# Three projection passes (keys, queries, values) in place of keys and values tile by tile, with the first unit's maxima moved among the values

**Profiler page.** The page is one execution under the profiler, slowest core; times in us unless marked ns, Lnnn a source line. Parts: engine busy times, 40 slices in busy tenths (PEclk is TensorE's granted clock), DMA queues, the critical chain, the costliest instruction groups (busy, mean ns, idle before and its releaser), DMA issues. The chain is left out here.

```text
span 2265.0 us, 26177 instructions
## 1 busy us (share of the span) xinstructions
PE 2173.0 (96%) x10022; PEld 1777.1 (78%) x10022; DVE 1192.2 (53%) x1514; ACT 1123.3 (50%) x1419; POOL 761.7 (34%) x364
## 2 busy tenths in 40 slices
PE   7999999999999988899999999999999998988789
PEld 5888888888888877688888888888888886766567
DVE  5322222222222256767667776666766767545654
ACT  4111111111111144488877778888787776432643
POOL 0100000000000001266666666666666666300000
PEclk9999999999999999899999999999999999999899
DMA  7343434343434377304021221304031221284232
GB/s 242 93 139 93 139 93 139 93 139 93 139 93 121 110 258 268 146 10 177 19 109 78 82 114 40 156 10 177 19 119 68 81 103 40 72 300 147 77 69 93
DMA packets 207609, 258.02 MB, mean 114 GB/s; under 512 B 24577, under 2 KB 166145, under 8 KB 200353
## 3 DMA queue, kind: packets, MB, share of 16 engines
q1 hardware_dynamic: 207520, 256.85, 34.1%
HBM read 167.69 MB, written 89.13 MB: 113 GB/s over the span
## 5 line engine op out<-in xcount | busy, mean ns | idle before, releaser
L997 POOL TENSOR_TENSOR probs_sums<-probs_sums,probs_copies 128x1024 f32<-128x1024 f32 x256 | 620.6, 2424 | 383.6 <-ACT probs_copies L1132 350.6
L1160 DVE TENSOR_REDUCE chunk_max<-psum 128x1 f32<-128x512 f32 (+1 forms) x544 | 366.1, 685 | 261.5 <-PE psum L1014 261.5
L1071 PE MATMUL psum<-probs_part,values 128*128 128x512 f32 x1632 | 434.6, 394 | 0.0
L1119 ACT ACTIVATE psum<-psum 128x1024 f32<-128x1024 f32 x326 | 277.6, 866 | 239.8 <-PE psum L1056 239.7
L426 PE MATMUL psum<-wk_part,key_rowsT_part 128*128 128x512 f32 x1632 | 382.1, 393 | 9.9 <-DVE wk_part L622 9.9
L426 PEld LDWEIGHTS psum<-wk_part,key_rowsT_part 128*128 128x128 f32 x1632 | 305.9, 189 | 72.6 <-issue 9.9
L1071 PEld LDWEIGHTS psum<-probs_part,values 128*128 128x128 f32 x1632 | 304.5, 188 | 68.0 <-issue 7.2
L1193 DVE TENSOR_TENSOR probs_part<-psum,probs_part 128x1024 fp32r<-128x1024 f32 x326 | 333.9, 1038 | 32.7 <-ACT probs_part L1139 32.6
L401 POOL TENSOR_TENSOR rms_small<-rms_small,minus_half 128x8 f32<-128x8 f32 x42 | 68.8, 1637 | 816.6 <-DVE rms_small L642 816.6
L1052 PE MATMUL psum<-queries,keysT_hi 128*128 128x512 f32 x1088 | 337.8, 392 | 4.4 <-DVE chunk_max L1160 2.2
L1139 ACT ACTIVATE probs_part<-psum 128x1024 fp32r<-128x1024 f32 x326 | 281.7, 885 | 0.4
(11 more groups left out here) (174 smaller groups left out, 2007.6 us busy)
## 6 DMA issues: line engine op xcount, KB each, us to landing
k_scratch<-q_part SPq DMA_DIRECT2D x68, 512.0 KB, 6.0
values<-v_scratch SPq DMA_DIRECT2D x8, 2304.0 KB, 8.6
v_scratch<-w_raw SPq DMA_DIRECT2D x34, 512.0 KB, 4.6
v_scratch<-v_out SPq DMA_DIRECT2D x34, 512.0 KB, 3.4
keysT_hi<-k_scratch SPq DMA_DIRECT2D x8, 2176.0 KB, 11.1
key_rows<-in_ctxT SPq DMA_DIRECT2D x32, 512.0 KB, 6.4
values<-v_scratch SPq DMA_DIRECT2D x8, 2048.0 KB, 9.1
wo_raw<-in_Wo SPq DMA_DIRECT2D x16, 1024.0 KB, 7.2
```

What stands on the lines that cost most here:

```text
L997: eng.tensor_tensor(sums[:, u % 2, :, :], sums[:, u % 2, :, :], copies[:, adds(u, s) % 2, :, :], ALU.add).then_inc(s_add, 1)
L1071: mm = eng.matmul(ps[:, O_BANK, :], values[:, v, 2 * s + t, :], probs[p][:, n % 3, t, :], start=(s == 0 and t == 0 and i == 0), stop=(s == ...
L1119: ins = eng.activation(ps[:, banks, :], ps[:, banks, :], ACT.Exp)
L1160: return eng.tensor_reduce(peaks[:, u % 2, c:c + count, chunk], ps[:, bank, :].rearrange("p (c n) -> p c n", c=count), AX.X, ALU.max)
```

**Old kernel.**

| what | value |
|---|---|
| median of 3 runs (lowest to highest) | 2262.28 us (2260.88 to 2268.5) |
| profiled execution, and its span | 2266.92 us, 2265.0 us |
| TensorE, VectorE, ScalarE, GpSimd busy | 96%, 53%, 50%, 34% |
| granted TensorE clock, mean | 0.98 of full speed |
| 80 to 790 us: TensorE busy, DMA share | 710.00 of 710.00 us, 0.39 |
| 820 to 890 us (queries): DMA share | 0.74 to 1.00 |
| a load of 512 KB of context rows, a store of 512 KB of keys: issue to landing, median | 6.4 us, 6.0 us |

**Computes.**

```python
kv = concatenate([context, latents], axis=1)          # (1, 4352, 1024)
q = rms_norm(heads(latents @ Wq), q_norm_w)           # 32 heads of 128
k = rms_norm(heads(kv @ Wk), k_norm_w)                #  8 heads of 128
v = heads(kv @ Wv)                                    #  8 heads of 128
probs = softmax(einsum('bhgqd,bhkd->bhgqk', q, k) / sqrt(128))
x = x + (probs @ v).reshape(...) @ Wo
```

**Change tried.** Keys of all 34 tiles first, then the queries, then the values of all tiles (latents first, then the context, whose rows are loaded and split a second time). Only Wk is loaded at the start; the first two chunks of Wq are loaded towards the end of the keys, Wv in two-piece steps during the queries. Turning a tile's keys comes one tile later, behind the next product. From the fourth value tile on, two of the 34 slots of the first unit's maxima are made with each tile, and the block of cross-attention has none of its own. The values lie in DRAM and in SBUF with high and low part side by side; the first 12 value tiles are loaded during the values.

```diff
@@ sync
             with eng.Fori(0, LAST) as i:
                 load(i + 1, 0)
-                store(i, 0)
+                store_keys(i, 0)
                 load(i + 1, 1)
-                store(i, 1)
...
+            load_query_weights(0)
+            store_keys(LAST, 0)
+            load_query_weights(1)
...
+            for c in range(4, Q_TILES):
+                store_queries(c - 4)
+                load_query_weights(c)
+                if c < 6:
+                    load_value_weights(2 * c - 4)
+                    load_value_weights(2 * c - 3)
...
+            for n in range(KEY_TILES):
+                store_values(n)
+                if n + 2 < CTX_TILES:
+                    load_again(n + 2)
...
@@ tensor
-                product(K_BANK, par, wk_piece, 0 if first else None).then_inc(s_k, 1)
-                wait(eng, s_vlo, t)
-                product(V_BANK, par, wv_piece, HID_TILES if first else None).then_inc(s_v, 1)
...
+            with eng.Fori(1, LAST) as i:
+                keys(i, 0)
+                turn_keys(i - 1, 1)
+                keys(i, 1)
+                turn_keys(i, 0)
+            keys(LAST, 0)
+            turn_keys(LAST - 1, 1)
+            turn_latents(0)
+            keys(LAST, 1)
+            turn_keys(LAST, 0)
+            turn_latents(1)
+            keys(LAST + 1, 0)
+            turn_keys(LAST, 1)
+            keys(LAST + 1, 1)
+            turn_keys(LAST + 1, 0)
...
+            def values(n):
+                if n >= 2:
+                    eng.wait_ge(s_lo, KEY_TILES + n - 1)
+                    eng.wait_ge(s_vlo, n - 1)
+                for k in range(HID_TILES):
+                    if k == HID_TILES // 2:
+                        first_maxima(n, 0)
+                    mm = product(value_bank(n), n % 2, k, s_wvlo if n == 0 else None)
+                mm.then_inc(s_v, 1)
+                first_maxima(n, 1)
...
+            queries(0, lambda: turn_keys(LAST + 1, 1))
+            queries(1)
+            turn_queries(0)
+            for c in range(2, Q_TILES - 1):
+                queries(c)
+                turn_queries(c - 1)
+            queries(Q_TILES - 1, lambda: turn_queries(Q_TILES - 2))
+            values(0)
+            turn_queries(Q_TILES - 1, LATENT_BANK)
+            for n in range(1, KEY_TILES):
+                values(n)
...
@@ vector, key loop
-                norm(i, 0)
-                split_rows(i, 0)
+                mean_squares(2 * i)
+                low_keys(i - 1, 1)
+                norm_keys(i, 0)
                 low(i + 1, 0)
...
@@ cross_attention, tensor
-            wait_unit(0)
-            for k in range(MAX_SLOTS):
-                wait(eng, s_fmax, k - 4)
-                maxima(0, k, k % 5).then_inc(s_first, 1)
```

More of the change, by code:

```diff
@@ L140, in __init__ @@
         self.s_qst = [core.sem(f"i_q_stored{n}") for n in range(2)]
+        self.s_vst = [core.sem(f"i_v_stored{n}") for n in range(2)]
         self.s_ost = core.sem("x_o_stored")
+        self.s_v = [core.sem(f"x_values_loaded{n}") for n in range(2)]
+        self.s_vfirst = core.sem("x_first_values_loaded")
+        self.s_first = core.sem("x_first_maxima_products")
+        self.s_fmax = core.sem("x_first_maxima")
+        self.s_max = core.sem("x_max")
+        self.s_spike = core.sem("x_minus_max_diagonal")
@@ new lines, in max_columns, with wait_unit, maxima @@
+    def max_columns(self, k):
+        if k < UNIT_TILES * MAX_CHUNKS:
+            return [(k // MAX_CHUNKS, k % MAX_CHUNKS, slice(0, BANK))]
+        k -= UNIT_TILES * MAX_CHUNKS
+        return [(2 * k + n, MAX_CHUNKS, slice(n * ROWS, (n + 1) * ROWS)) for n in range(2)]
+    def wait_unit(self, eng, u):
+        eng.wait_ge(self.s_q[u % 3], 16 * (u // 3 + 1))
+        if u % 2 == 0:
+            eng.wait_ge(self.s_khi[u // 2 % 2], 16 * (u // 4 + 1))
+    def maxima(self, eng, u, k, bank):
+        for c, chunk, at in self.max_columns(k):
+            width = at.stop - at.start
+            mm = eng.matmul(self.ps[:, bank, at], self.queries[:, u % 3, 0, c * P:(c + 1) * P],
+                            self.keysT_hi[u // 2 % 2][:, chunk * BANK:chunk * BANK + width], start=True, stop=True)
+        return mm
@@ new lines, in chunk_maximum, with minus_maxima @@
+    def chunk_maximum(self, eng, u, k, bank):
+        columns = self.max_columns(k)
+        c, chunk = columns[0][0:2]
+        count = len(columns)
+        return eng.tensor_reduce(self.peaks[:, u % 2, c:c + count, chunk],
+                                 self.ps[:, bank, :].rearrange("p (c n) -> p c n", c=count), AX.X, ALU.max)
+    def minus_maxima(self, eng, u):
+        shape = [P, UNIT_TILES, P]
+        eng.tensor_reduce(self.minus_max[:, u % 2, :], self.peaks[:, u % 2, :, :], AX.X, ALU.max,
+                          negate=True).then_inc(self.s_max, 1)
+        eng.wait_ge(self.s_max, u + 1)
+        eng.tensor_tensor(self.spike[:, u % 2, :, :], self.core.ident[:, :].unsqueeze(1).broadcast_to(shape),
+                          over_last(self.minus_max[:, u % 2, :], shape), ALU.mult).then_inc(self.s_spike, 1)
@@ new lines, in load_values, with load_first_values, load_early_values, load_late_values @@
+    def load_values(self, eng, v_scratch, j, at, loaded):
+        eng.dma_start(self.values[:, at, :, :].bitcast(F32), v_scratch[j, :, at, :, :]).then_inc(loaded, 16)
+    def load_first_values(self, eng, v_scratch):
+        self.load_values(eng, v_scratch, 0, slice(0, FIRST_TILES), self.s_vfirst)
+    def load_early_values(self, eng, v_scratch, j):
+        self.load_values(eng, v_scratch, j, slice(0 if j else FIRST_TILES, EARLY_TILES), self.s_v[0])
+    def load_late_values(self, eng, v_scratch, j):
+        self.load_values(eng, v_scratch, j, slice(EARLY_TILES, KEY_TILES), self.s_v[1])
@@ L245, in project_inputs @@
     s_rstd = core.sem("i_rstd_ready")
-    s_w = [core.sem(f"i_w_loaded{n}") for n in range(4)]
-    s_whi = core.sem("i_w_hi")
-    s_wlo = core.sem("i_w_lo")
+    s_wk = [core.sem(f"i_wk_loaded{n}") for n in range(4)]
+    s_wq = [core.sem(f"i_wq_loaded{n}") for n in range(4)]
+    s_wv = [core.sem(f"i_wv_loaded{n}") for n in range(2)]
+    s_wkhi = core.sem("i_wk_hi")
+    s_wklo = core.sem("i_wk_lo")
+    s_wqhi = core.sem("i_wq_hi")
+    s_wqlo = core.sem("i_wq_lo")
+    s_wvhi = core.sem("i_wv_hi")
+    s_wvlo = core.sem("i_wv_lo")
     s_rows = [core.sem(f"i_rows_loaded{n}") for n in range(2)]
@@ L270, in project_inputs, with wq_raw, wq_piece, by_tile @@
     s_kst = [core.sem(f"i_k_stored{n}") for n in range(2)]
[L271 to L279, removed]
+    s_vst, s_qst = shared.s_vst, shared.s_qst
+    def wq_raw(h):
+        return (w_raw, v_out)[h // 2][:, h % 2, :]
+    def wq_piece(m, par, h):
+        part = (wq_first, *wq_rest)[2 * m + h // 2]
+        return part[:, 2 * (h % 2):2 * (h % 2) + 2, par * BANK:(par + 1) * BANK]
+    def by_tile(raw):
+        return raw.rearrange("p (k n) -> p k n", n=BANK)
     def kT_out(m, par):
         return q_part[m][:, par, :, :].rearrange("p g r -> p (g r)")
[L285 to L301, removed]
+    def v_rows(par):
+        return (w_raw, v_out)[par][:, :, :].rearrange("p two n -> p (two n)").rearrange("p (h m d) -> p h m d", m=2, d=DIM)
+    def value_bank(n):
+        return ROW_BANKS[n % 2]
     with nc.Block() as block:
@@ L318, in load_q_weights, with load_again, load_key_weights @@
-            def load_q_weights(i, par):
-                c = 2 * i + par
+                load_tile(2 * i + par, par)
+            def load_again(t):
+                if t < 2:
+                    eng.wait_ge(s_qt, Q_TILES - 1 + t)
+                else:
+                    eng.wait_ge(s_lo, KEY_TILES + t - 1)
+                load_tile(t, t % 2)
+            def load_key_weights(k):
+                wait(eng, s_wklo, k - 3)
+                eng.dma_start(wq_raw(k % 4), a["Wk"][k * P:(k + 1) * P, :]).then_inc(s_wk[k % 4], 16)
@@ L334, in store, with load_value_weights, store_keys @@
+            def load_value_weights(k):
+                if k < 2:
+                    eng.wait_ge(s_kt, KEY_TILES)
+                else:
+                    eng.wait_ge(s_wvlo, k - 1)
+                eng.dma_start(k_out[:, k % 2, :], a["Wv"][k * P:(k + 1) * P, :]).then_inc(s_wv[k % 2], 16)
+            def store_keys(i, par):
                 t = 2 * i + par
[L335 to L338, removed]
@@ new lines, in _ @@
+            store_keys(LAST, 1)
+            store_keys(LAST + 1, 0)
+            load_query_weights(2)
+            store_keys(LAST + 1, 1)
+            load_value_weights(0)
+            load_value_weights(1)
+            load_query_weights(3)
+            load_value_weights(2)
+            load_value_weights(3)
+            for c in range(4, Q_TILES):
[4 more added lines that the diff above has]
+                    load_value_weights(2 * c - 3)
@@ L373, in _ @@
+            for c in range(Q_TILES - 4, Q_TILES - 1):
+                store_queries(c)
             for par in range(2):
```

(284 more changed lines are left out.)

332 lines of the change are left out of this document (120 added, 212 removed).

**Outcome.** New time over old: 1.0039, so close to no change.

The changed kernel takes 2274.43 us in the median of 14 runs (2271.68 to 2277.44); the kernel before took 2266.48 us in 14 runs beside them. The ratio is 1.0039, 95% interval 1.003 to 1.0047: 8 us slower, where 27 us less were forecast. The profiled execution has a span of 2272.7 us.

What follows compares the result with a forecast made beforehand. The prediction took TensorE to bound the kernel, with only gaps around the projections to move: 7 + 9 + 20 - 7 - 2 = 27 us off 2262.28, so 2235 us, range 2222 to 2254 us.

Steps and rivals of the forecast that it cites:

- What it can move are the gaps before, between and after the projections: Whole kernel: TensorE's products stay the same, so only gaps around the projections change; 27 us less in sum.
- Stalls of the key pass: Key pass: a row load queued behind two key stores lands at 10 to 11 us; 2 us lost in all.
- The strongest way to lose: Row loads miss their slack by 3 us on each key tile and the query pass starves for weights: 2275 us.
- Start: First two key tiles: with only the key weights loaded, the second tile follows the first; about 7 us saved.
- queries: Query pass: the first two chunks' weights are fetched while keys still run; about 9 us saved.
- boundary: Between projections and scores: the maxima products run among the values, a block change stays; about 20 us saved.
- normalization of the latents: After the last context tile's keys: no value product hides the latents' normalization; 6 to 8 us lost.

**Why the prediction was wrong.**

The main cause is two losses that the forecast had at nothing and at 2 us, and that together took back more than its gain of 27 us. Moved tile addresses slowed the matmuls of cross-attention, 20 us: with the old offsets restored by padding alone, the changed kernel took 2254.57 us for 2274.43. Row loads issued behind the key stores held up the key pass, 22 us: with these loads issued first alone, it took 2251.29 us. With both losses removed, and the passes, the layout and the maxima left as changed, the kernel took 2235.47 us, against 2264.11 for the kernel before beside it.

- **"What it can move are the gaps before, between and after the projections", so the later stages cost what they did.** This step failed: the cost of cross-attention was put at no change without a reason. The products are as many (10022 matmuls in both), but three tiles moved into the shared part pushed keysT_hi1, the values, the probabilities and ones_f32r 320 bytes modulo 512 away from their old offsets, and in cross-attention one matmul then starts 231.3 ns after the last instead of 227.0, with no wait and at the same granted clock of 1.00. Shown from both sides: 704 unused bytes that restore the offsets brought the changed kernel from 2274 to 2254.57 us, and 320 unused bytes put into the kernel before made it 2283.85 us for 2264.11.
- **Stalls of the key pass, counted as 2 us.** The mechanism was right, the size was not: 22 us. A tile's row load stands behind two key stores, and the stores wait for the turned keys. The chain was forecast as stores 4 us after the product's end, the load landing at 10 to 11, its split done at 12.7 and needed by the next product at 13.1. In the trace the stores are issued 4.0 us after it (202.15 to 206.17), ScalarE starts on the landed rows at 11.4 and VectorE ends the split at 13.8; the product starts at 13.9. A slack of 0.4 us, worked out from a sum with 1 us of doubt, was taken as nearly whole. The tile then loses about 0.9 us, every second time, and 0.25 us in between, 14 us in all. The other 8 us fall on four early tiles, where VectorE's row statistics of the latents lengthened the chain and one wait was 4.10 us; the forecast has no term for that. With the loads issued ahead of the key stores and nothing else changed, every tile took 11.8 us and the key pass was 22.0 us shorter.
- **The strongest way to lose** named the row loads, with a miss of 3 us on each tile and a query pass short of weights, at 2275 us. The time fits by chance: the tiles lost 0.8 us on the mean, the query pass ran without a gap, and the other half of the loss was the addresses.
- **Start, queries and boundary (7, 9 and 20 us saved), normalization of the latents (6 to 8 lost)** came nearly as forecast. The second tile's keys start at 25.04 us instead of 42.51, with a value product and a turn less before them (12.2 us of work), so the start saved 5 us and not 7; the second query chunk waits for nothing, the scores follow the values after 3.50 us, and the latents cost 7.7 us. With both losses removed the scores start at 900.29 us instead of 930.46.

The Trainium skill's page "DMA: Bandwidth & Descriptors", section "Queues, rings and completion order", says that the descriptors of one ring are consumed in order. The traces fit that: behind two key stores a row load landed 5.8 us after its issue, and ahead of them after 4.0 us. Of the 11.4 us from the product's end to the landed rows, 5.6 us lie ahead of the load's issue, which SyncE's program reaches only after the stores.

**What to carry to other kernels.**

After a change that adds or moves tiles, compare the start of one matmul with that of the next in stages that the change does not touch, and the busy time at an equal number of instructions: a loss there is no wait, and no view of waits shows it. Keep the offsets of tiles that a matmul loop uses together equal modulo 512 bytes, as a first try; a pad behind small tiles was enough here. No run moved all the tiles together, so whether their agreement counts or the offset itself is open. When a stage gets shorter, look for loads that stand in a queue behind a store which waits for the stage's own result, and issue them earlier: a slack of half a microsecond per tile is no slack.

**What the runs showed of the hardware.**

That 320 bytes of offset cost 1.9% of the matmul rate was not expected. The distance was 227.0 to 227.2 ns in the four traces with the old offsets modulo 512 and 230.9 to 231.3 ns in the four without. The slower distances repeat every four units of cross-attention: in the changed kernel a matmul with keysT_hi before one with keysT_lo has 234.5 ns in the 3rd and 7th unit and 229.3 in the 5th and 9th (means worked out from the record starts; 226.8 to 227.1 in these units before), as the buffers of keys, diagonal and maxima come round. So it goes by addresses and not by chance.

Which two accesses get in each other's way is not shown: the tiles that moved are read by TensorE and read or written by ScalarE, VectorE and GpSimd, and no run told these apart. The traces narrow it. Inside a run of six value matmuls both of TensorE's own tiles, values and probabilities, moved by the same amount, and from the second to the fifth the distance is 230.5 ns for 227.1 before. Of two score matmuls in a row with queries and keysT_hi0, which both stayed, the distance is 231.9 to 233.3 ns (units 1, 2, 5, 6, 9, 10, 13 and 14) for 226.7 to 227.1 before. So neither the offset between a matmul's own two tiles nor their own new address accounts for all of it. The Trainium skill's page "SBUF — State Buffer", section "Who interferes with whom", says "PE and ACT never wait on anyone". The matmul distances here are hard to square with that for TensorE, but what the slower matmuls wait for no run shows.
